# Message pass of a graph network: the order of VectorE's work within a tile

### What is the reference?

```python
msg_in = concatenate([x[row], edge_attr], axis=-1)      # row: source node of each edge
h = msg_in @ W1 + b1                                    # 256 wide
h = gelu(layernorm(h, g1, be1))                         # exact GELU
msg = h @ W2 + b2
agg = segment_sum(msg, col, num_segments=x.shape[0])    # col: destination node
```

### What was edited?

The load of eight offsets into registers moves from the end of every even tile to the odd tile before it, right behind the scalings. Two of the four choices move ahead of the bias additions; the other two stand behind the first and the second sum addition, and signal `sel_ready` there. Every sum addition is followed by one link, and each of these two choices by another, so all ten links stand among longer instructions. The number of instructions stays.

```diff
                     last.then_inc(z_free, 1)
+                    if b == 1:
+                        dve.load(offs, off[0:1, bass.ds((2 * j + s // 2) * W, W)])
+                    def choice(c):
+                        return v.tensor_scalar(cols(sel[b], c), iota, loc[:, bass.ds(q * 4 + c, 1)], None, ALU.is_equal)
+
+                    choice(0)
+                    choice(1)
                     chain = iter(())
...
                         if inside(q - 1):
                             add_sum(1 - b, c, pair[0][:, :], 2).then_inc(sum_stored, 1)
                         take(chain)
-                        one = v.tensor_scalar(cols(sel[b], c), iota, loc[:, bass.ds(q * 4 + c, 1)], None, ALU.is_equal)
+                        if c == 0:
+                            choice(2)
+                            take(chain)
+                        elif c == 1:
+                            choice(3).then_inc(sel_ready, 1)
+                            take(chain)
                         if inside(q - 1):
                             dve.wait_ge(sum_stored, 4 * (q - 1) + c + 1)
-                    one.then_inc(sel_ready, 1)
                     if inside(q - 1):
                         dve.sem_inc(sums_added)
                     while ch.k % 10 and inside(q + 1):
                         take(chain)
                     ch.after(ch.at + ch.k)
-                    if b == 0:
-                        dve.load(offs, off[0:1, bass.ds((2 * j + s // 2) * W, W)])
```

### What did one profiled run look like?

How to read it: one execution, slowest core, us unless ns; L and a number is a source line. 1 busy time by engine, 2 the same in 40 slices (tenths; PEclk the granted TensorE clock), 3 DMA queues, 4 the chain that set the end, 5 groups by cost and what they waited for, 6 DMA issues and landing times. The chain is left out here.

```text
span 17930.2 us, 257460 instructions
## 1 busy us (share of the span) xinstructions
PE 10866.5 (61%) x55629; PEld 8596.4 (48%) x55629; DVE 10681.3 (60%) x39352; ACT 2575.9 (14%) x6436; POOL 12642.2 (71%) x13124
## 2 busy tenths in 40 slices
PE   3444454888888439999777775344446777644444
PEld 1111110677777325556566665333336666633333
DVE  7767797888888776666544445444445444344444
ACT  0000000444444214444200000000000000000000
POOL 4777767677777727777777776777755777767775
PEclk7555555999999769999855555555555555555555
DMA  3111110233333312222322224222232222322224
GB/s 119 37 38 39 39 43 23 84 89 89 88 89 89 50 38 52 52 52 52 61 52 52 52 52 78 56 52 52 52 58 61 52 52 52 49 60 52 52 52 70
DMA packets 912575, 1045.38 MB, mean 58 GB/s; under 512 B 451104, under 2 KB 720296, under 8 KB 909602
## 3 DMA queue, kind: packets, MB, share of 16 engines
q0 software_dynamic: 446464, 793.91, 19.8%
q1 hardware_dynamic: 463586, 242.56, 4.8%
q10 hardware_dynamic: 2240, 6.40, 0.1%
HBM read 909.11 MB, written 132.86 MB: 58 GB/s over the span
## 5 line engine op out<-in xcount | busy, mean ns | idle before, releaser
L973 PE MATMUL pair<-work 128*128 128x128 f32 x16640 | 3903.2, 409 | 3997.2 <-DMA work<-h_rows,idx 1806.8
L1525 DVE TENSOR_TENSOR acc<-acc,pair 128x128 f32 (+1 forms) x9984 | 3279.5, 328 | 5087.6 <-PE pair L973 3551.6
L670 POOL DMA_INDIRECT work<-h_rows,idx x4992 | 4765.1, 955 | 1918.9 <-issue 1278.8
L973 PEld LDWEIGHTS pair<-work 128*128 128x128 f32 x16640 | 3366.4, 300 | 4349.1 <-issue 3600.4
L670 POOL DMA_INDIRECT work<-l3a_rows,idx x1664 | 1578.1, 948 | 754.1 <-issue 390.3
L656 POOL DMA_INDIRECT work<-tab_p,idx x1664 | 1624.1, 976 | 674.8 <-issue 561.5
L636 POOL DMA_INDIRECT rec_d<-work,small x1568 | 1524.4, 972 | 683.3 <-issue 660.1
L670 POOL DMA_INDIRECT work<-l3b_rows,idx x1664 | 1578.0, 948 | 596.1 <-issue 389.4
L1514 DVE TENSOR_SCALAR work<-consts,loc 128x128 f32<-128x128 f32 x6656 | 1491.1, 298 | 686.1 <-DVE acc L1525 685.4
L1009 PE MATMUL pair<-work,rel 128*128 128x512 bf16 x4992 | 1157.1, 382 | 0.0
L1111 PE MATMUL pair<-w1b,work 128*128 128x256 f32 x3328 | 1022.7, 389 | 164.2 <-ACT work L749 95.8
(11 more groups left out here) (258 smaller groups left out, 14429.5 us busy)
## 6 DMA issues: line engine op xcount, KB each, us to landing
work<-h_rows,idx POOLq DMA_INDIRECT x4992
rec_d<-acc SPq DMA_DIRECT2D x8, 3762.0 KB, 44.2
acc<-rec_d SPq DMA_DIRECT2D x13, 2304.0 KB
work<-rec_d SPq DMA_DIRECT2D x208, 144.0 KB, 2.4
work<-tab_p,idx POOLq DMA_INDIRECT x1664
work<-l3a_rows,idx POOLq DMA_INDIRECT x1664
work<-l3b_rows,idx POOLq DMA_INDIRECT x1664
rec_d<-work,small POOLq DMA_INDIRECT x1568
```

What stands on the lines that cost most here:

```text
L670: pool.indirect_dma_start(out=ring_128[:, slot, :], out_offset=None, in_=TABLES[n][:, :], in_offset=bass.IndirectOffsetOnAxis(ap=idx[:, t: ...
L973: last = mm(pair[h][:, at + c * P:at + (c + 1) * P], ring_128[:, slot + c, :], cols(sel_p[s], c), start=True, stop=True)
L1525: return v.tensor_tensor(dst, dst, srcv, ALU.add)
```

### What were the times without the change?

| | us |
|---|---|
| median of 3 runs | 17944.82 |
| lowest, highest | 17912.47, 17945.74 |
| the profiled execution's own time | 17932.01 |
| its span | 17930.2 |
| VectorE busy in the span | 10681.3 (60%) |
| TensorE busy in the span | 10866.5 (61%) |
| GpSimd busy in the span | 12642.2 (71%) |

### Faster or slower?

The kernel now needs 0.67% less time.

The kernel takes 17813.69 us (median; 17812.75 to 17823.33) where the kernel before takes 17942.5 us: a ratio of 0.9933, with a 95% interval of 0.9916 to 0.995, or 129 us less. The profiled execution took 17812.75 us, with a span of 17811.0 us.

What follows compares the result with a forecast made beforehand. VectorE bounds the message pass: 6.77 - 0.40 - 0.14 = 6.23 us a tile, but GpSimd's 6.41 us plus semaphores makes about 6.5. Saving 0.27 us times 416 tiles is 112 us: likeliest 17835 us, range 17745 to 17925.

Steps and rivals of the forecast that it cites:

- VectorE sets the pace: Message pass: VectorE bounds each tile, 6.77 us, idle before the scalings only behind its own last chain link.
- The load vanishes behind the scalings, 0.40 us a tile on average: Register load in two tiles of four: moved behind queued scalings of 1.66 us, its 0.81 us gap disappears, 0.40 us per tile.
- The two trailing links save 0.34 us, two uncovered sum additions cost 0.1 us each, net 0.14 us: Tile's tail before the scalings: links move behind longer work, the last two sum additions lose their covering choice; 0.14 us less.
- The 0.1 us of an uncovered addition: Last two sum additions of a tile: each loses the choice that covered its completion, an estimated 0.1 us each.
- GpSimd follows closely, so the tile comes to about 6.5 us: Message pass: GpSimd's gathers, placement and issue gaps take 6.41 us without semaphore costs, so the new tile takes about 6.5 us.
- the order's term: VectorE's new order of choices, links and sum additions in the message pass: 0.14 us less per tile.
- The way to a slower kernel: Message pass: load waits until scalings drain, uncovered additions cost 0.1 us per tile net, giving 17985 us; slower had chance 0.06.
- the load's term: VectorE's register load in the message pass: hidden behind the scalings, it saves 0.40 us per tile.

### Why was the prediction right: the load vanished, the order was worth almost nothing?

The main cause is the register load. At the end of every second tile VectorE had run out of work, waited for its last chain link, and then loaded eight registers; its datapath stood idle for 0.81 us. Behind the next tile's four queued scalings the load costs nothing visible: in the trace the next instructions start 1.58 us after the scalings with the load and without it. With the load moved alone the kernel took 137.5 us less (17773.28 against 17910.78 us) and the message pass 133.3 us less; with the full change 129 us and 130.5 us. With the new order alone it took 17905.92 us, a ratio of 0.9997 (0.9988 to 1.0007).

The Trainium skill, "Perfetto Trace Analysis", section "DVE / Act Engine Instruction (TENSOR_ADD, Activation, etc)", says that VectorE's sequencer pushes an instruction into a wait queue and is then free to decode the next, while the engine works later. The trace agrees: 0.81 us of idle time with an empty queue, no added time behind 1.66 us of queued scalings.

Point by point; "GpSimd relieved" stands for kernels in which 312 of GpSimd's 416 placements were moved out of the message pass to later stages:

- "VectorE sets the pace": right. With GpSimd relieved, the message pass of the kernel before fell by only 11.7 of 2815.9 us, and GpSimd waited 596.9 of 2500 us for TensorE.
- "The load vanishes behind the scalings, 0.40 us a tile on average": the mechanism is right, the size a little high. With GpSimd relieved, moving the load took the message pass from 2804.2 to 2660.2 us, 0.35 us a tile (on two chips). The idle time of 0.81 us was not all the load's: the distance in which the load stood shrank by 0.75 to 0.77 us. The remaining 0.03 us a tile or so went into small lengthenings elsewhere in the tile.
- "The two trailing links save 0.34 us, two uncovered sum additions cost 0.1 us each, net 0.14 us": this step failed. With GpSimd relieved, the new order gained 6.3 us beside the moved load, 0.015 us a tile. The tail behind the fourth sum addition did get shorter by 0.33 us on average, from 1.16 to 0.83 us, but that this is the predicted 0.34 us is chance: a choice and two links left it, and 0.24 us of idle time behind the last link came in. That the last addition, its semaphore and the last link now end just ahead of the scalings is the likely reason; no run tests it alone. The sum additions take 0.15 us more on average, with one choice fewer and two links more between the first and the fourth: they stand 0.67 us apart with a choice and two links and 0.56 us with one link alone, where all stood 0.60 us apart with a choice and a link. The two choices ahead of the bias additions cost 0.19 us there. The 0.1 us of an uncovered addition rested on no row, and the prediction put the links and choices at nothing in the places where they went.
- "GpSimd follows closely, so the tile comes to about 6.5 us": right. After the change only 8.6 us of GpSimd's 2500 us are waits for TensorE, nearly all the rest is busy time and a gap of 0.30 us at each instruction, and a tile takes 6.46 us. But it is not alone: with GpSimd relieved the message pass takes 2653.9 us, 6.38 us a tile, so GpSimd holds back 31.5 us (22.4 us with the load moved alone, both on one chip) and VectorE comes next. The prediction had put VectorE's own pace at 6.23 us; without the order's term, and with the load at 0.35 us, it is 6.77 - 0.35 = 6.42 us.
- The way to a slower kernel, that the load would wait until the scalings had drained, did not come about. (Its sum, 17945 + 0.1 x 416, is 17986.6 us and not 17985.)

That the forecast of 112 us came near the measured 129 us was in part luck. The order's term was far too large, but the limit that GpSimd sets cut it off: without that limit the prediction's own terms give 0.54 x 416 = 225 us, where 2804.2 - 2653.9 = 150.3 us were measured with GpSimd relieved. The measured 129 us is the load's term under GpSimd's limit.

The Trainium skill, "Perfetto Trace Analysis", section "DMA Instruction — SWDGE (GPSIMD)", says that the profiled end of such an instruction is the end of descriptor generation and not of the data's movement. The trace is in line with it: GpSimd's gathers of 0.98 us follow one another at gaps of 0.30 us, while TensorE waited 257 times for rows still on their way.

### What carries over to other kernels?

Look at what stands in an engine's stream after it has waited for its own last result: a register load there was exposed (about 0.75 us here), and it was free right behind a batch of long queued instructions. Reordering instructions that were already dense moved the exposed waits about and saved little; add up all distances of a tile, on average over a loop turn, and not only the one that gets shorter. Before promising the whole gap, work out the next engine's own pace, its issue gaps included.

### What did the runs show of the hardware?

GpSimd with hardly a wait is not 100% busy by its instructions: with the full change its busy time was 1904.4 of 2500 us (76%), and nearly all the rest was a gap of 0.30 us ahead of each indirect DMA. An engine that shows 76% and hardly any wait can be the limit: with 312 of its 416 placements moved elsewhere, the message pass took 31.5 us less (22.4 us less with the load moved alone).

The records of VectorE's instructions overlap at their ends: bias additions with a link between them were recorded with 0.42 us, but stood 0.40 to 0.41 us apart together with the link, whose own record is 0.16 to 0.17 us. A sum of recorded durations overstates such a stream, while the distance from start to start prices it.
